# A twelve-block transformer on one core: L3 attention staged over five units a step, and L0 cross attention with its loads in another order and one normalisation

**Trace summary.** How to read it: one execution, slowest core, us unless ns; L and a number is a source line. 1 busy time by engine, 2 the same in 40 slices (tenths; PEclk the granted TensorE clock), 3 DMA queues, 4 the chain that set the end, 5 groups by cost and what they waited for, 6 DMA issues and landing times.

```text
span 3305.9 us, 45884 instructions
## 1 busy us (share of the span) xinstructions
PE 2598.3 (79%) x18381; PEld 1897.0 (57%) x18381; DVE 1819.9 (55%) x4251; ACT 1014.9 (31%) x2355; POOL 532.0 (16%) x522
## 2 busy tenths in 40 slices
PE   3899898899998887765569959999545888866593
PEld 2466646444587786452458848888324777634442
DVE  3555434466312777348411156766567777565547
ACT  1333311133210332123311135555103666332234
POOL 2222200000121001102010043333002333200000
PEclk8899999899999877887579979999857999976676
DMA  2001000222211330000276421111011111100000
GB/s 107 23 24 26 13 25 1 88 70 70 80 48 34 108 102 8 0 2 1 108 269 256 168 92 51 51 52 37 5 53 66 59 59 59 44 1 2 3 1 13
DMA packets 46964, 188.21 MB, mean 57 GB/s; under 512 B 6400, under 2 KB 20512, under 8 KB 42144
## 3 DMA queue, kind: packets, MB, share of 16 engines
q1 hardware_dynamic: 45216, 181.09, 16.0%
q0 software_dynamic: 1536, 4.20, 0.4%
HBM read 175.01 MB, written 9.18 MB: 56 GB/s over the span
## 4 chain that ended last, share of the span: by engine, by line
PE 65%; DVE 21%; ACT 7%; issue 4%; POOL 2%; DMA 1%; SPq 0%; DVEq 0%; POOLq 0%; ACTq 0%
PE bank L504 52%; DVE L_attn_scratch L3688 2%; PE bank L576 2%; PE bank L2793 2%; PE bank L514 1%; DVE stats L544 1%; ACT weights L2822 1%; PE bank L893 1%; PE bank L1933 1%; ACT L_attn_scratch L3609 1%; PE bank L3563 1%; DVE L_xattn_scratch L1883 1%; DVE L_xattn_scratch L1881 1%; PE bank L1197 1%; DVE L_xattn_parts L3180 1%
## 5 line engine op out<-in xcount | busy, mean ns | idle before, releaser
L504 PE MATMUL bank<-L_xattn_parts 128*128 128x258 f32 (+1 forms) x2304 | 414.0, 334 | 29.7 <-DVE L_xattn_parts L3180 13.7
L504 PEld LDWEIGHTS bank<-L_xattn_parts 128*128 128x128 f32 x2304 | 342.9, 192 | 84.8 <-issue 44.3
L2920 POOL TENSOR_SCALAR weights<-weights,L_xattn_scratch 128x257 f32<-128x257 f32 x256 | 234.4, 934 | 481.0 <-DVE L_xattn_scratch L2863 481.0
L504 PE MATMUL bank<-L_ffn_scratch,weights 128*128 128x512 f32 (+2 forms) x548 | 234.4, 587 | 0.0
L504 PE MATMUL bank<-L_ffn_scratch 128*128 128x128 f32 (+4 forms) x1396 | 211.2, 305 | 11.3 <-DVE L_ffn_scratch L3415 10.7
L504 PEld LDWEIGHTS bank<-L_ffn_scratch 128*128 128x128 f32 (+3 forms) x1396 | 176.6, 183 | 39.2 <-issue 17.3
L504 PE MATMUL bank<-weights,L_xattn_scratch 128*128 128x512 f32 (+2 forms) x420 | 171.5, 554 | 13.9 <-DVE L_xattn_scratch L1085 10.8
L504 PE MATMUL bank<-L_xattn_scratch 128*128 128x64 f32 (+3 forms) x928 | 162.5, 332 | 23.2 <-ACT L_xattn_scratch L942 17.0
L504 PEld LDWEIGHTS bank<-L_ffn_scratch,weights 128*128 128x128 f32 (+1 forms) x548 | 104.2, 200 | 129.7 <-issue 129.4
L2822 ACT ACTIVATE weights<-bank,L_xattn_scratch 128x257 f32<-128x257 f32 x256 | 118.3, 473 | 194.7 <-DVE L_xattn_scratch L2858 194.7
L504 PE MATMUL bank<-L_ffn_more_parts,L_ffn_parts 128*128 128x512 f32 x768 | 175.9, 392 | 0.0
(11 more groups left out here) (500 smaller groups left out, 4956.2 us busy)
## 6 DMA issues: line engine op xcount, KB each, us to landing
L_ffn_scratch<-in_s_Wgu SPq DMA_DIRECT2D x23, 2144.0 KB, 9.0
L_xattn_scratch<-in_ctx SPq DMA_DIRECT2D x54, 579.0 KB, 3.7
weights<-in_s_eW SPq DMA_DIRECT2D x32, 512.0 KB, 3.7
L_xattn_scratch<-in_ctx_twice SPq DMA_DIRECT2D x22, 579.0 KB, 3.7
XN<-in_s_eW SPq DMA_DIRECT2D x32, 256.0 KB, 2.8
L_xattn_scratch<-in_ctx SPq DMA_DIRECT2D x32, 193.0 KB, 2.4
weights<-in_ctx_twice SPq DMA_DIRECT2D x10, 579.0 KB, 3.8
weights<-in_ctx SPq DMA_DIRECT2D x10, 579.0 KB, 3.7
```

Of the source, the lines that this page charges most:

```text
L504: done = pe.e.matmul(out, lhsT=l, rhs=r, start=first and i == 0, stop=stop and i == n - 1)
L2920: g.e.tensor_scalar(p, p, total, None, ALU.mult).then_inc(*g.did("weights_divided"))
```

**Old kernel.**

| | before |
|---|---|
| median of 3 runs | 3318.22 us (3314.63 to 3321.63) |
| profiled execution, its own time | 3307.16 us |
| its span, mean granted PE clock | 3305.9 us, 0.861 |
| busy: PE, DVE, ACT, POOL | 79%, 55%, 31%, 16% of the span |
| chain that ended last: PE, DVE, ACT | 65%, 21%, 7% of the span |
| 0 to 71 us (L0 up to the latents): PE, DVE, ACT busy | 14.9, 30.3, 6.9 us |
| 2926 to 3130 us (loop of L3 attention): PE, DVE, ACT busy | 121.0, 122.2, 60.2 us |
| granted PE clock of these two stretches | 0.90, 0.61 |

**Task.**

```python
# block 1, L0 cross attention (64-wide heads, 4 of them)
x = x + L0_xattn(ctx_768, layernorm(x), mask, ...)   # inside: latents = layernorm(.) * ln_l_g + ln_l_b
                                                     # q = rms-normalised heads of latents @ Wq, times qn_g; keys likewise with kn_g
# block 11, L3 attention (16 heads of 16, 64 compressed keys per head)
cw   = exp(qc . k - max)                      # (b, h, c, s)
norm = cumsum(cw, -1)
kv_c = cumsum(cw[..., None] * [k, v]) / norm[..., None]
sw   = softmax(q . k_c)
o    = sw . v_c
x    = x + o @ Wo.T + bo
```

**Modification.** L3 attention: a step now holds, on PE, the key sums of unit i, the scores of i-1, the outputs of i-4, the products of i, the pairs of i-3, the key transpose of i+1, the weight transpose of i-2 and the output transpose. DVE and ScalarE (ACT) lists follow the same split. The output transposes go to bank 7 instead of bank 2; there are three rooms for the reciprocals and two for the scores.

L0 cross attention: `X` and the constants get a semaphore each, and only the engines that use them wait for each; the next block's weights are issued after the contexts, the mask and the last rows; the two layer normalisations become one with an adjusted variance; the queries are squared (on ACT), summed and scaled in four pairs of tiles; the gain of the queries is applied per row as they are copied out of PSUM after the transpose; GpSimd clears its rooms first, and the mask is prepared after the queries.

```diff
@@ L3 attention
-    m.cwT, m.rn, m.s, m.wT = rooms(2, HU * C), rooms(2, HU * C), rooms(3, HU * C), c.tmp(HU * C)
+    m.cwT, m.rn, m.s, m.wT = rooms(2, HU * C), rooms(3, HU * C), rooms(2, HU * C), c.tmp(HU * C)
+def l3_attn_step(part, u):
+    if 0 <= u < L3A_UNITS:
+        part(u)
@@ l3_attn_pe (norms split into norms and products; the other parts keep their bodies)
     def turn_keys(u):
-        pe.wait_ge(at("key_exponentials", 8 * (t // 4) + 7), at("heads_scaled", u - 3))
+        pe.wait_ge(at("key_exponentials", 8 * (t // 4) + 7), at("heads_scaled", u - 5))
     def norms(u):
-        pe.wait_ge(at("act_keys", u), at("inverse_norms", u - 1), at("outputs_turned", 2 * ((u - 4) // DC) + 1))
+        pe.wait_ge(at("act_keys", u), at("inverse_norms", u - 1))
     def outputs(u):
-        pe.wait_ge(at("pairs_masked", 2 * u + 1), at("act_keys", min(u + 2, L3A_UNITS - 1)))
+        pe.wait_ge(at("pairs_masked", 2 * u + 1), at("act_keys", min(u + 4, L3A_UNITS - 1)))
-    l3_attn_steps(nothing, turn_outputs, turn_keys, turn_weights, norms, pairs, scores, outputs)
+    for i in range(-1, L3A_UNITS + 4):
+        l3_attn_step(norms, i)
+        l3_attn_step(scores, i - 1)
+        l3_attn_step(outputs, i - 4)
+        l3_attn_step(products, i)
+        l3_attn_step(pairs, i - 3)
+        l3_attn_step(turn_keys, i + 1)
+        l3_attn_step(turn_weights, i - 2)
+        l3_attn_step(turn_outputs, i - 4)
@@ l3_attn_act
+    for i in range(-1, L3A_UNITS + 2):
+        l3_attn_step(turn_keys, i + 1)
+        l3_attn_step(scores, i - 1)
+        l3_attn_step(turn_weights, i - 2)
@@ l3_attn_dve (norms is now the reciprocal alone, products the two masks)
+    for i in range(-1, L3A_UNITS + 5):
+        l3_attn_step(turn_outputs, i - 5)
+        l3_attn_step(pairs, i - 4)
+        l3_attn_step(norms, i)
+        l3_attn_step(outputs, i - 4)
+        l3_attn_step(weights, i - 2)
+        l3_attn_step(scores, i - 1)
+        l3_attn_step(products, i)
+        l3_attn_step(dequantise, i)
@@ L0 cross attention: build, sync queue
-        for q in (c.pe, c.dve, c.act, c.pool):
-            q.wait_ge(c.at("x_and_consts_loaded", 1, 16))
+        for q in (c.pe, c.act):
+            q.wait_ge(c.consts_ready)
+        c.dve.wait_ge(c.at("x_loaded", 0, 16))
@@ l0_xattn_sp (before, it was issued ahead of the contexts)
     sp.e.dma_start(m.last, c.dram["ctx_last"]).then_inc(*sp.did("last_rows_loaded", 16))
+    c.load_next()
@@ l0_xattn_dve
+    normalise_dve(c, c.X, m.q, gain=1.0 + LN_EPS, shift=LN_EPS ** 2)
+    v.wait_ge(c.consts_ready, c.ready)
+    turn_dve(c, c.XT, c.w("gl"), c.w("bl"))
+    for n in range(TILES // 2 + 2):
+        if n < TILES // 2:
+            v.wait_ge(at("projected", n))
+            v.e.tensor_copy(m.q[:, pair(n)], B[4 + n]).then_inc(*v.did("dve_projected"))
+        if 1 <= n <= TILES // 2:
+            v.wait_ge(at("query_squared", n - 1))
+            v.e.tensor_reduce(norms(n - 1), m.heads(c.XN[:, pair(n - 1)]), AX, ALU.add).then_inc(*v.did("dve_step"))
+            ...
+        if n >= 2:
+            q = m.heads(m.q[:, pair(n - 2)])
+            v.wait_ge(at("query_norm", n - 2))
+            v.e.tensor_tensor(q, q, each(norms(n - 2), L0X_DK), ALU.mult).then_inc(*v.did("query_scaled"))
     mask_dve(c, m)
-    normalise_dve(c, c.X, c.XN)
-    normalise_dve(c, c.XN, m.q, call=1, ready=lambda t: at("normal", t))
-    v.e.tensor_tensor(c.XN, m.q, m.q, ALU.mult).then_inc(*v.did("dve_step"))
-    v.e.tensor_reduce(m.norm, m.heads(c.XN), AX, ALU.add).then_inc(*v.did("dve_step"))
-    v.e.tensor_tensor(m.heads(m.q), m.heads(m.q), each(m.norm, L0X_DK), ALU.mult).then_inc(*v.did("dve_step"))
-    v.e.tensor_tensor(m.heads(m.q), m.heads(m.q), rows_of(m.gq, TILES * L0X_H), ALU.mult).then_inc(*v.did("query_gained"))
@@ l0_xattn_pool
+    g.e.memset(m.spread, 0.0).then_inc(*g.did("spread_cleared"))
+    g.wait_ge(c.consts_ready)
+    normalise_pool(c)
     mask_pool(c, m)
-    normalise_pool(c)
-    normalise_pool(c, call=1)
-    g.e.tensor_tensor(m.norm, m.norm, mhalf[:, :TILES * L0X_H], ALU.pow).then_inc(*g.did("query_norm"))
+    for n in range(TILES // 2):
+        norm = m.norm[:, n * 2 * L0X_H:(n + 1) * 2 * L0X_H]
+        g.wait_ge(at("query_squares", n))
+        g.e.tensor_tensor(norm, norm, mhalf[:, :2 * L0X_H], ALU.pow).then_inc(*g.did("query_norm"))
```

More of the change, by code:

```diff
@@ L129, in host_layout @@
             "gl": col(L(b, "ln_l_g")), "bl": col(L(b, "ln_l_b")),
-            "qn": wide(L(b, "qn_g")), "kn": wide(L(b, "kn_g"))}
+            "qn": np.tile(L(b, "qn_g"), 2)[:, None], "kn": np.tile(L(b, "kn_g"), 2)[:, None]}
     b = "L0_attn"
@@ L248 @@
     ("mask_ready", "masked", "experts_added"),
-    ("query_gained", "queries_low", "row_maxima"),
+    ("gain_ready", "queries_low", "row_maxima"),
     ("keys_low", "line_maximum", "query_squares"),
@@ L427, in begin @@
             self.load_weights(name, area)
[L428 to L432, removed]
+        self.next, self.other = (nxt, self.areas[1 - area]), 1 - area
+        self.ready = self.named(f"weights{area}_loaded"), self.loaded[area]
+        if name != "L0_xattn":
+            self.load_next()
+            for q in (self.pe, self.dve, self.act, self.pool):
+                q.wait_ge(self.consts_ready, self.ready)
         self.area, self.name, self.tail, self.tail_next = self.areas[area], name, self.WEIGHTS, self.WEIGHTS
-        self.next = nxt, self.areas[1 - area]
-        self.next_ready = self.named(f"weights{1 - area}_loaded"), self.loaded[1 - area]
         self.upper_memory.close()
@@ L442, in begin, with load_next @@
         self.block_no += 1
+    def load_next(self):
+        name, other = self.next[0], self.other
+        if name:
+            self.load_weights(name, other)
+        self.next_ready = self.named(f"weights{other}_loaded"), self.loaded[other]
     def w(self, piece):
@@ L534, in halves, with normalise_dve @@
     return [(h, slice(4 * h, 4 * h + 4), range(4 * h, 4 * h + 4)) for h in range(2)]
-def normalise_dve(c, src, dst, call=0, ready=None):
+def normalise_dve(c, src, dst, call=0, ready=None, gain=1.0, shift=LN_EPS):
     v = c.dve
@@ L549, in normalise_dve @@
         v.wait_ge(v.last())
-        v.e.tensor_scalar(c.rstd[:, hs], c.meanvar[:, hs, 1], LN_EPS, None, ALU.add).then_inc(*v.did("variance"))
+        v.e.tensor_scalar(c.rstd[:, hs], c.meanvar[:, hs, 1], gain, shift, ALU.mult, ALU.add).then_inc(*v.did("variance"))
     for h, hs, tiles in halves():
@@ L746, in l0_xattn_memory @@
     m.vlat, m.vlast = c.XN, c.tmp(D)
-    m.gq = c.tmp(L0X_DK)
+    m.gq = c.tmp(1)
     m.norm, m.lat_norm = c.tmp(TILES * L0X_H), c.tmp((TILES + 1) * L0X_H)
@@ L797, in l0_xattn_pe @@
     eye = c.const("eye")
-    turn_pe(c, m.q, lambda t: at("normal", TILES + t))
+    turn_pe(c, m.q, lambda t: at("normal", t))
+    pe.wait_ge(c.ready)
     for n in range(TILES // 2):
@@ L805, in l0_xattn_pe @@
         done.then_inc(*pe.did("projected"))
-    turn_pe(c, m.q, lambda t: at("query_gained", 0))
+    turn_pe(c, m.q, lambda t: at("query_scaled", t // 2))
     pe.wait_ge(at("last_normal", 0), at("dve_projected", 0))
@@ L812, in latents @@
     def latents():
-        pe.wait_ge(at("queries_spread_act", 1), at("queries_spread_dve", 1), at("act_projected", 1), at("dve_projected", 1),
-                   at("last_features", 1))
+        pe.wait_ge(at("queries_spread_act", 1), at("queries_spread_dve", 1), at("dve_projected", 3), at("last_features", 1))
         for t, bank in enumerate(m.latent_bank):
@@ L917, in l0_xattn_act @@
     a, at, B = c.act, c.at, c.banks
[L918 to L921, removed]
+    a.wait_ge(c.ready)
+    for n in range(TILES // 2):
+        a.wait_ge(at("dve_projected", n))
+        a.e.activation(c.XN[:, 2 * n:2 * n + 2], m.q[:, 2 * n:2 * n + 2], ACT.Square).then_inc(*a.did("query_squared"))
+    a.wait_ge(at("gain_ready", 0))
+    for n in range(4):
+        half, k = divmod(n, DC)
+        a.wait_ge(at("turned", 4 + n))
+        a.e.activation(c.xn_features[:, k, half * HALF:(half + 1) * HALF], B[n], ACT.Identity, scale=m.gq
+                       ).then_inc(*a.did("features"))
     a.wait_ge(a.last(), at("spread_cleared", 0))
@@ L977, in l0_xattn_dve @@
     v, at, B = c.dve, c.at, c.banks
-    mask_dve(c, m)
-    normalise_dve(c, c.X, c.XN)
-    normalise_dve(c, c.XN, m.q, call=1, ready=lambda t: at("normal", t))
[L981 to L986, removed]
@@ L987, in l0_xattn_dve @@
-    v.wait_ge(v.last(), at("act_projected", 1))
-    v.e.tensor_tensor(c.XN, m.q, m.q, ALU.mult).then_inc(*v.did("dve_step"))
-    v.wait_ge(v.last())
-    v.e.tensor_reduce(m.norm, m.heads(c.XN), AX, ALU.add).then_inc(*v.did("dve_step"))
-    v.wait_ge(v.last())
-    v.e.tensor_scalar(m.norm, m.norm, 1.0 / L0X_DK, L0X_EPS ** 2, ALU.mult, ALU.max).then_inc(*v.did("query_squares"))
-    v.wait_ge(at("query_norm", 0))
-    v.e.tensor_tensor(m.heads(m.q), m.heads(m.q), each(m.norm, L0X_DK), ALU.mult).then_inc(*v.did("dve_step"))
@@ L995, in l0_xattn_dve @@
```

(149 more changed lines are left out.)

**Forecast.** The prediction took waits between engines, not one busy engine, to hold both L0 and L3 attention, on the path that sets the end. 3318 - 38 (L0) - 60 (L3, after its drain) = 3220 us, range 3204 to 3237 us.

**After the run.** The kernel now needs 3.5% less time.

| | before | after |
|---|---|---|
| median, 4 runs each on one chip | 3316.62 us (3314.63 to 3321.63) | 3200.35 us (3194.57 to 3202.55) |
| ratio | | 0.9645 (0.9627 to 0.9662), faster |
| span of the profiled execution, granted PE clock | 3305.9 us, 0.861 | 3198.1 us, 0.876 |

The kernel is 116 us faster by the medians and 107.8 us by the two traces.

What follows compares the result with a forecast made beforehand.

Steps and rivals of the forecast that it cites:

- The L0 term: L0 cross attention: with X alone awaited, latents start near 33 to 34 us instead of 71.24, saving 38 us.
- its 10 us: L0, projections' end to latents: last pair's copy, square, sum, POOL power, scaling, transposes, copies and last rows, about 10 us.
- a quarter of 5.42: L0, last pair: POOL's power estimated at about 1.4 us, a quarter of the earlier 5.42 us.
- The L3 term: L3 attention loop: 8.6 us a unit instead of 12.7; 4.1 us times 15 gives 62 us saved.
- a ring of about 8.2 us: L3 loop, what stays: key sums (2.07 us, low clock), reciprocal 3.36, head scaling, key transpose, copy; about 8.2 us.
- DVE's own work of 7.6 us a unit: L3 loop: DVE busy 122.2 of 204 us, 7.6 us a unit; with dequantising about as long as the ring.
- The drain: End of L3 attention: a longer drain costs some 2 us of the 62 us saved.
- The route to slower: L3, five units in flight: in-order lists block each other, 16 us a unit, 3333 us; chance of slower 0.02.

**Why the prediction was right in direction and short in size.**

The forecast was 3220 us, 98 us less than before; measured were 3200.35 us, below the range's low end of 3204.

**The main cause of the measured outcome** is the L3 attention loop. Its 16 units were one ring of waits of 12.7 us each through reciprocal, masks, scores, then exponentials beside the key transpose, key copy and key sums; with the stages of five units interleaved, the waits overlap, and first to last reciprocal fell from 190.7 to 111.5 us while DVE's busy time in it went only from 114.0 to 106.3 us. Less 7.6 us for a longer drain (the stretch from the last reciprocal to the first output projection), that is 71.7 of the 107.8 us between the traces; with the L3 part alone the kernel took 3242.35 against 3308.55 us. The rest is L0 cross attention, whose latents start 36.4 us earlier; with that part alone it took 3276.94 us. That DVE's work did not set the old pace and does in the main set the new one was shown by taking the same 17.6 us of DVE work (the dequantising of the next block's weights) out of both loops: from first to last reciprocal 102.6 us in place of 111.5 in the new one, 192.2 in place of 190.7 in the old one.

**The L0 term (38 us)** was nearly right: 36.4 us, and 34.1 with the L0 part alone, where the same projections took 3.0 us longer. Waiting for X alone brought the statistics to 5.63 us, and projections started at 15.77 (16 was forecast). The last pair then took 12 us from the end of the projections to the latents, where 10 were forecast. A part of that is POOL's power on 8 columns, which took 1.63 to 2.01 us and not a quarter of 5.42, so that the last piece also stood behind the third; the copy of the last pair began 0.9 us after the projections' end, behind DVE's scaling of an earlier pair. The forecast did not split its 10 us, so the rest cannot be assigned.

**The L3 term (8.6 us a unit, 62 us)** is the step that was mis-sized: it came to 79.3 us. The forecast had a ring of about 8.2 us and DVE's own work of 7.6 us a unit, and took 8.6, above both, with no reason given. Two things were missed.
- The same figure was taken for all 15 distances. The first three were 5.6, 5.2 and 6.1 us, since a filling pipeline has no pairs or outputs to do yet, and weights only in the third. The other twelve came to 94.6 us, 7.9 each. The fill gave 6.8 us (3 times the difference of 7.9 and 5.6).
- The ring was costed at PE's low clock, with key sums of 2.07 us. The denser loop was granted more, 0.84 on average in place of 0.61 of full speed: the key sums took between 1.02 and 2.08 us, unit by unit. DVE waited for key sums in only 4 units, the first among them (4.0 of the 7.0 us), and the steady pace was 7.9 us and not 8.6, with DVE busy for 7.5 of it: the pace was near the forecast's own figure for DVE's work and not its ring. That is 0.7 us times 15, 10.7 us. How much of it the clock made was not tried by itself; by the forecast's ring at the low clock, 8.2 us, fifteen distances would be 123 us (an estimate), so 68 of the 79.3 us would be there without it. The Trainium skill says in "TensorE: Matmul & The Clock Gate", section "What's actually happening", that the throttled state is the default and activity releases it; the trace agrees in direction, with 0.61 where PE was busy for 60% of the loop and 0.84 where it was for 74%, but the share alone does not give the clock: in the old loop without its dequantising it was 0.54 with PE busy for 61%.

**The drain (2 us)** was also mis-sized, the other way: 7.6 us. Work that the fill skips is done at the end; the scores of the last unit started 8.3 us after its reciprocal and not 3.8, because PE waited for DVE, whose list first had the weights and scores of the units before, the mask, a dequantising step and the copies. Both DVE (14.7 us against 10.8) and PE (16.1 against 10.9) had more to do there.

**The sum.** By the traces the change is worth 107.8 us, 9.8 more than the 98 forecast: 17.3 too little for the L3 loop, in part made up by 5.6 too little for its drain and 1.6 too much for L0, which is luck. The other 10 us of the miss are no part of the mechanism: the forecast took differences from traces and laid them on the first median of before, 3318 us, which came out at 3316.62, and the medians are 8.5 us further apart than the two profiled executions. Without these 10 us the time would have been near 3210 us, inside the range.

**The route to slower**, in-order lists blocking each other at 16 us a unit, did not show: a unit took 7.9 us, and from first to last reciprocal DVE was idle for 5.2 us, where it had been for 76.8.

**What to carry to other kernels.**

Where no engine is busy for most of a loop, follow one ring from an instruction to its own next occurrence. If it passes through several engines, interleaving units is worth at most the idle time of the engine with the most work, and the new pace is that engine's work, provided that no ring that is left takes longer; here it was 7.5 us of work at a pace of 7.9. Cost fill, steady pace and drain apart: the first steps of a deeper pipeline are cheap because their work is done at the end. Before shortening an instruction, ask which branches join behind it; a branch that ends almost as late takes over most of what is saved.

**What the runs showed of the hardware.**

A reciprocal of 128x512 from PSUM took 3.36 us on DVE, where a product of two operands of that size took 0.64 to 0.69, so it was 43% of the 7.9 us of a unit. The Trainium skill, "VectorE: DVE Perf Modes", section "The TRN2 errata", gives (N+151)/0.96 ns for an fp32 `tensor_tensor` add of N columns, measured at 691 ns for 512; most products here took 0.68 to 0.69 us, which agrees, and some 0.64. The reciprocal is nearly five times that.

POOL's power to -0.5 took 5.42 us for 32 columns and 1.63 to 2.01 (median 1.64) for 8, so a quarter of the columns is about 30% of the time.

Executions of one kernel differ with the clock that is granted to PE: the kernel before took 3300.9 us at a mean of 0.863 and 3325.3 at 0.852 on one chip, 24.4 us apart, which is more than the 19.7 us by which the forecast was off.
